# The selective-scan stage of a two-layer network: a loop body of eight sequences instead of two, and two pieces of work at other steps

## The edit

The hardware loop's body holds eight sequences (15 turns and one unrolled body) instead of two; the semaphore counts are scaled to that, and the last loads are left out by sequence rather than by body. On ScalarE the middle part of B and C is made 7 steps after its matmul and not 5: for the second piece of B and C (matmul at step 32) that moves it from step 37, where it stood ahead of the silu of z, to step 39, behind it. GpSimd's low part and the DMAs of the parts follow two steps later too. GpSimd's second product with C moves from the chunk's scan step 10 (behind the input term for the next chunk's first two steps) to scan step 8 (ahead of that input term).

```diff
 STEPS = CH * DS
-PAIR = 2 * STEPS
+SEQS = 8
+BODY = SEQS * STEPS
+CHUNKS = SEQS * CH
...
-def mamba(nc, d, pairs):
+def mamba(nc, d, sequences):
...
         def bodies(eng, body):
 
-            if pairs > 1:
-                with eng.Fori(0, pairs - 1) as i:
-                    body(i, False)
-            body(pairs - 1, True)
+            with eng.Fori(0, sequences // SEQS - 1) as i:
+                body(i, False)
+            body(sequences // SEQS - 1, True)
...
             def body(i, last):
-                for p in range(2):
-                    n = i * 2 + p
-                    more = not (last and p == 1)
+                for p in range(SEQS):
+                    n, j = i * SEQS + p, p % 2
+                    more = not (last and p == SEQS - 1)
...
-                            for kind, e in (USERS.get(st - 8, ("", 0)),):
+                            for kind, e in (USERS.get(st - 10, ("", 0)),):
                                 if kind == "bc":
                                     spill_parts(n + 1, e, False)
-                            for kind, e in (USERS.get(st - 10, ("", 0)),):
+                            for kind, e in (USERS.get(st - 12, ("", 0)),):
                                 if kind == "bc":
                                     load_parts(n + 1, e, False)
...
                         if more:
-                            kind, e = USERS.get(st - 5, ("", 0))
+                            kind, e = USERS.get(st - 7, ("", 0))
                             if kind == "bc":
                                 middle(n + 1, e)
                             if st == SILU_U_AT:
-                                silu_u(n + 1, 1 - p)
+                                silu_u(n + 1, 1 - j)
                             if st == SILU_Z_AT:
-                                silu_z(n + 1, 1 - p)
+                                silu_z(n + 1, 1 - j)
...
             def step(i, k, last):
-                if k % 2 == 0 and not (last and k >= PAIR):
+                if k % 2 == 0 and not (last and k >= BODY):
                     input_terms(i, k)
                 r = k % DS
-                if r == 12 and not (last and k >= PAIR):
+                if r == 12 and not (last and k >= BODY):
                     times_c(i, k - r, 0)
-                if r == 0 and not (isinstance(i, int) and i == 0 and k == 0) and not (last and k > PAIR):
-                    times_c(i, k - DS, 2)
+                if r == 14 and not (last and k >= BODY):
+                    times_c(i, k - r, 2)
...
-                            kind, e = USERS.get(st - 7, ("", 0))
+                            kind, e = USERS.get(st - 9, ("", 0))
                             if kind == "bc":
                                 low(n + 1, e)
```

More of the change, by code:

```diff
@@ L169, in bodies @@
         def bodies(eng, body):
-            if pairs > 1:
-                with eng.Fori(0, pairs - 1) as i:
-                    body(i, False)
-            body(pairs - 1, True)
+            with eng.Fori(0, sequences // SEQS - 1) as i:
+                body(i, False)
+            body(sequences // SEQS - 1, True)
         def where(k):
-            k %= PAIR
-            return k // STEPS, k % STEPS // DS, k % DS // DB, k % DB
+            return k // STEPS % 2, k % STEPS // DS, k % DS // DB, k % DB
         def filled(i, k):
-            return i * (CH * SG * 16) + (k // DS // 2 + 1) * SG * 16
+            return i * (CHUNKS // 2 * SG * 16) + (k // DS // 2 + 1) * SG * 16
         ctx.callback(clear_semaphores, nc, sems)
@@ L254, in bc_in_dram @@
                 n = 16 * BC_PIECES[c // 2]
-                return s_spill_bc[c // 2], i * (2 * n) + (k // STEPS + 1) * n
+                return s_spill_bc[c // 2], i * (SEQS * n) + (k // STEPS + 1) * n
             def copy4(i, k):
@@ L260, in copy4 @@
                 slot = k // DS % 2
-                used = (s_da, i * PAIR + (k - DS + CREDIT)), (s_dbu, i * (PAIR // 2) + ((k - DS) // 2 + CREDIT))
+                used = (s_da, i * BODY + (k - DS + CREDIT)), (s_dbu, i * (BODY // 2) + ((k - DS) // 2 + CREDIT))
                 for q, (dst, done, full) in enumerate(((delta4, s_spill_d, s_delta4), (du4, s_spill_u, s_du4))):
-                    wait_for(sp, (done[c], i * 32 + (k // STEPS + 1) * 16), used[q])
+                    wait_for(sp, (done[c], i * (SEQS * 16) + (k // STEPS + 1) * 16), used[q])
                     for b in range(SG):
@@ L271, in b_load @@
                 j, c, g, _ = where(k)
-                wait_for(sp, bc_in_dram(i, k), (s_dbu, i * (PAIR // 2) + ((k - DS + RUN) // 2 + CREDIT)))
+                wait_for(sp, bc_in_dram(i, k), (s_dbu, i * (BODY // 2) + ((k - DS + RUN) // 2 + CREDIT)))
                 for b in range(SG):
@@ L280, in c_load @@
                 j, c, _, _ = where(k)
-                wait_for(sp, bc_in_dram(i, k), (s_pmul, i * (4 * CH) + (k // DS * 2 + CREDIT)))
+                wait_for(sp, bc_in_dram(i, k), (s_pmul, i * (2 * CHUNKS) + (k // DS * 2 + CREDIT)))
                 for b in range(SG):
@@ L315, in body @@
             def body(i, last):
-                for p in range(2):
-                    n = i * 2 + p
-                    more = not (last and p == 1)
+                for p in range(SEQS):
+                    n, j = i * SEQS + p, p % 2
+                    more = not (last and p == SEQS - 1)
                     for st in range(STEPS):
                         k = p * STEPS + st
-                        step(i, k, lambda q: not (last and q >= PAIR))
+                        step(i, k, lambda q: not (last and q >= BODY))
                         if more:
@@ L324, in body @@
                             if kind == "v" and e % 2:
-                                spill(n + 1, 1 - p, e // 2, False)
+                                spill(n + 1, 1 - j, e // 2, False)
                             for kind, e in (USERS.get(st - 2, ("", 0)),):
                                 if kind == "bc":
-                                    spill_bc(n + 1, 1 - p, e, False)
-                            for kind, e in (USERS.get(st - 8, ("", 0)),):
+                                    spill_bc(n + 1, 1 - j, e, False)
+                            for kind, e in (USERS.get(st - 10, ("", 0)),):
                                 if kind == "bc":
                                     spill_parts(n + 1, e, False)
-                            for kind, e in (USERS.get(st - 10, ("", 0)),):
+                            for kind, e in (USERS.get(st - 12, ("", 0)),):
                                 if kind == "bc":
@@ L336, in body @@
                         if kind == "o":
-                            if not last:
+                            if not (last and p >= SEQS - 2):
                                 sp.wait_ge(s_of, n * CH + (c + 1 + CREDIT))
-                                load(n + 2, p, c)
+                                load(n + 2, j, c)
                             sp.wait_ge(s_oe, n * CH + (c + 1 + CREDIT))
@@ L346, in _ @@
             bodies(sp, body)
-            sp.wait_ge(s_st, 32 * CH * 2 * pairs + 16)
+            sp.wait_ge(s_st, 32 * CH * sequences + 16)
         @block.tensor
@@ L404, in c_row @@
                 if g == 1 and a == 0:
-                    pe.wait_ge(s_parts[c // 2], i * (2 * 16 * SPLIT) + (k // STEPS + 1) * 16 * SPLIT)
-                pe.wait_ge(s_mul, i * (2 * CH * TIMES) + (k // DS * TIMES + (g - 1) * 2 + a + CREDIT))
+                    pe.wait_ge(s_parts[c // 2], i * (SEQS * 16 * SPLIT) + (k // STEPS + 1) * 16 * SPLIT)
+                pe.wait_ge(s_mul, i * (CHUNKS * TIMES) + (k // DS * TIMES + (g - 1) * 2 + a + CREDIT))
                 t = c * LC + a * HB
@@ L412, in diag @@
                 j, c, _, _ = where(k)
-                pe.wait_ge(s_gate, i * (2 * CH) + (k // DS + CREDIT))
+                pe.wait_ge(s_gate, i * CHUNKS + (k // DS + CREDIT))
                 for a in range(2):
@@ L420, in y_add @@
                 if g == 0:
-                    pe.wait_ge(s_pmul, i * (4 * CH) + (k // DS * 2 + 2 + CREDIT))
+                    pe.wait_ge(s_pmul, i * (2 * CHUNKS) + (k // DS * 2 + 2 + CREDIT))
                 else:
-                    pe.wait_ge(s_mul, i * (2 * CH * TIMES) + (k // DS * TIMES + (g - 1) * 2 + a + 1 + CREDIT))
+                    pe.wait_ge(s_mul, i * (CHUNKS * TIMES) + (k // DS * TIMES + (g - 1) * 2 + a + 1 + CREDIT))
                 for b in range(DB):
@@ L484, in body @@
                     for st in range(STEPS):
-                        step(i, p * STEPS + st, lambda q: not (last and q >= PAIR))
+                        step(i, p * STEPS + st, lambda q: not (last and q >= BODY))
                         if st in users:
@@ L494, in body @@
                             if users[st][0] == "o":
-                                out(n, p, users[st][1])
+                                out(n, j, users[st][1])
                             else:
-                                fill(users[st], n + 1, 1 - p)
```

(65 more changed lines are left out.)

## The program it belongs to

```python
xz = jnp.einsum('bld,ed->ble', xc, in_proj_w)
xm, z = jnp.split(xz, 2, axis=-1)
xpad = jnp.pad(xm, ((0, 0), (d_conv - 1, 0), (0, 0)))
xconv = conv_b + sum((conv_w[:, k] * xpad[:, k:k + L, :] for k in range(d_conv)))
xconv = jax.nn.silu(xconv)
x_dbl = jnp.einsum('bld,ed->ble', xconv, x_proj_w)
dt_raw, Bm, Cm = x_dbl[..., :dt_rank], x_dbl[..., dt_rank:dt_rank + d_state], x_dbl[..., dt_rank + d_state:]
delta = jax.nn.softplus(jnp.einsum('blr,dr->bld', dt_raw, dt_proj_w) + dt_proj_b)
A = -jnp.exp(A_log)

def step(h, inp):
    d_t, B_t, C_t, u_t = inp
    dA = jnp.exp(d_t[:, :, None] * A)
    h = dA * h + d_t[:, :, None] * B_t[:, None, :] * u_t[:, :, None]
    y = jnp.einsum('bds,bs->bd', h, C_t)
    return (h, y)
...
y = ys.swapaxes(0, 1) + xconv * D_p
y = y * jax.nn.silu(z)
return jnp.einsum('bld,md->blm', y, out_proj_w)
```

## Baseline

| what | us or share |
|---|---|
| median of 3 runs | 21640.5 (21634.65 to 21658.7) |
| the profiled execution: its own time, its span | 21658.86, 21657.1 |
| busy over the whole span: TensorE, VectorE, ScalarE, GpSimd | 72%, 83%, 52%, 74% |
| mean of one scan on VectorE, of one exponential on ScalarE | 1.8, 0.9 |
| mean of one input term (two steps), of one product with C on GpSimd | 3.4, 3.2 |
| mean busy share of the DMA engines from 5000 to 9000 us | 0.67 |

### Its profile

One profiled execution on the slowest core, in us unless ns is written; L12 is line 12 of the kernel. 1 busy time (PEld: TensorE's weight loads), 2 busy tenths in 40 slices (PEclk: granted clock), 3 DMA queues, 4 the chain that ended last, 5 costly groups with the idle time before them and its releaser, 6 DMA issues. The chain is left out here.

```text
span 21657.1 us, 234427 instructions
## 1 busy us (share of the span) xinstructions
PE 15552.7 (72%) x59692; PEld 5793.7 (27%) x59692; DVE 17878.6 (83%) x14538; ACT 11283.7 (52%) x14133; POOL 15989.3 (74%) x5612
## 2 busy tenths in 40 slices
PE   6566666666666666666666666666666499999999
PEld 3211111111111111111111111111111155556666
DVE  4399999999999999999999999999999722229998
ACT  6555555555555555555555555555555421115555
POOL 3388888888888888888888888888888732314444
PEclk8766666666666666666666666666666699999999
DMA  4466666666666666666666666666666523323333
GB/s 167 142 161 167 163 166 164 163 165 163 167 166 162 167 162 166 162 164 166 164 166 165 162 166 162 167 163 164 165 164 167 144 86 124 112 72 113 117 117 113
DMA packets 1421733, 3290.49 MB, mean 152 GB/s; under 512 B 293105, under 2 KB 516100, under 8 KB 1377284
## 3 DMA queue, kind: packets, MB, share of 16 engines
q1 hardware_dynamic: 1420548, 3279.76, 58.0%
HBM read 2555.89 MB, written 700.71 MB: 150 GB/s over the span
## 5 line engine op out<-in xcount | busy, mean ns | idle before, releaser
L658 POOL TENSOR_TENSOR dbu<-du,bb 128x1536 f32<-128x1536 f32 x3072 | 10545.8, 3442 | 2103.4 <-DVE h L757 2083.6
L568 ACT ACTIVATE psum_da<-delta,a_neg 128x768 f32<-128x768 f32 x6144 | 5521.7, 903 | 5798.5 <-DVE h L757 5694.6
L757 DVE TENSOR_TENSOR_SCAN h<-psum_da,h,dbu 128x768 f32<-128x768 f32 x4096 | 7225.6, 1799 | 120.2 <-ACT psum_da L568 84.2
L757 DVE TENSOR_TENSOR_SCAN h<-psum_da,dbu 128x768 f32<-128x768 f32 x2048 | 3496.3, 1740 | 943.5 <-ACT psum_da L568 561.1
L425 PE MATMUL psum_y<-h,fold 128*32 128x384 f32 x24576 | 3885.9, 738 | 150.5 <-POOL h L666 150.0
L764 DVE TENSOR_TENSOR h<-h,psum_c 128x1536 f32<-128x1536 f32 x2304 | 3976.2, 1726 | 1.0 <-PE psum_c L408 1.0
L408 PE MATMUL psum_c<-parts,pick 96*128 96x384 bf16 x2304 | 1015.6, 441 | 3990.5 <-DVE h L764 3982.9
L666 POOL TENSOR_TENSOR h<-h,cb 128x1536 f32<-128x1536 f32 x768 | 2438.1, 3175 | 0.0
L1226 PE MATMUL proj_psum<-proj_y,proj_w 128*128 128x384 f32 x6144 | 1991.5, 487 | 17.2 <-ACT proj_y L1303 17.2
L408 PEld LDWEIGHTS psum_c<-parts,pick 96*128 96x128 bf16 x2304 | 233.4, 101 | 6250.7 <-DVE h L764 6194.7
L416 PE MATMUL psum_y<-u,diag_d 128*128 128x384 f32 x1536 | 1115.7, 881 | 528.6 <-DVE z L772 528.6
(11 more groups left out here) (239 smaller groups left out, 20048.7 us busy)
## 6 DMA issues: line engine op xcount, KB each, us to landing
delta<-delta_spill SPq DMA_DIRECT2D x1536, 384.0 KB, 6.9
du<-delta_spill SPq DMA_DIRECT2D x1536, 384.0 KB, 12.2
bb<-bc_spill SPq DMA_DIRECT2D x6144, 96.0 KB, 2.5
delta_spill<-delta SPq DMA_DIRECT2D x384, 384.0 KB, 5.9
delta_spill<-du SPq DMA_DIRECT2D x384, 384.0 KB, 3.9
cb<-bc_spill SPq DMA_DIRECT2D x1536, 96.0 KB, 2.3
xs<-normed_input SPq DMA_DIRECT2D x640, 192.0 KB, 3.4
norm_x<-in_x SPq DMA_DIRECT2D x64, 1152.0 KB, 13.5
```

What stands on the lines that cost most here:

```text
L568: act.activation(psum_da[k % DA_RING][:, 0:LC], delta4[k // DS % 2][:, b, :], ACT.Exp, scale=a_neg[:, g * DB + b:g * DB + b + 1]).then_inc ...
L658: pool.tensor_tensor(dbu[k // 2 % DBU_RING][:], du4[k // DS % 2][:, b:b + 2, :], spread(bb[g][:], 2, LC), ALU.mult).then_inc(s_dbu, 1)
L757: dve.tensor_tensor_scan(hk[:, 1:LC + 1], psum_da[k % DA_RING][:, 0:LC], dbu[k // 2 % DBU_RING][:, k % 2, :], hk[:, LC:LC + 1] if c else 0 ...
```

## Measured

New time over old: 0.9605, so faster.

| | median us | lowest to highest | ratio to before, 95% interval |
|---|---|---|---|
| before | 21648.5 | 21634.7 to 21658.7 | |
| changed | 20799.6 | 20788.3 to 20805.3 | 0.9605 [0.9593, 0.9617] |

The change takes 849 us away, 3.9%. 20860 us was forecast, with a range of 20770 to 21050.

The account below looks back on a forecast made before the run. VectorE was taken to set the pace in the scan stage, so only its idle time could be won. 21640 - 275 (jumps) - 515 (silu of z) + 10 (30 gained, 40 new waits) = 20860 us, range 20770 to 21050.

Parts of the forecast that it names:

- VectorE sets the pace: Scan stage: VectorE is busy 3709 of 4000 us, so its idle time, 7% of the stage, is what can be won.
- VectorE's wait of 4.43 us would fall to 0.4 us: Silu of z on ScalarE: with the middle part behind it, the exponential starts earlier; 127 sequences x 4.05 us = 515 us less.
- The step that failed: Scan loop's jump back: VectorE stands still about 5.8 us each time; 48 fewer jumps x 5.75 us = 275 us less.
- The rival that a long straight body stalls for its code as the jump does: Scan loop body: only the second term, 515 us, would be left, about 21130 us; no chance given.
- The third step: GpSimd's second product with C, made earlier: takes away VectorE's short waits for the fold into y, perhaps 30 us.
- 40 us of new waits: Scan stage: set against the 30 us gain, since GpSimd will be over 90% busy once the period shrinks.
- The feared slower outcome: GpSimd's product ahead of its input term: VectorE waits 3.16 us in 384 chunks, 1213 us, about 22070 us; doubted, no chance given.

## Afterwards

### Why the prediction was right, and where it was right for a wrong reason

The kernel was forecast to lose 780 us and lost 849 us; it ended at 20799.6 us, inside 20770 to 21050. That VectorE sets the pace and only its idle time can be won held: its busy time over the whole run hardly moved (17879 and 17849 us), while in the stretch from 5000 to 9000 us it rose from 3709 to 3938 of 4000 us, since more of the work falls into the same time. But the sum came out in part by luck, because errors in its terms offset each other: the scan stage lost 932 us, 152 more than the sum, and a later stage gave 83 back.

**The main cause is the middle part's move.** Done alone it made the kernel before 720 us faster (ratio 0.9666, interval 0.9650 to 0.9682), 85% of the whole effect. It does two things of about equal size.

- On ScalarE it takes a wait for GpSimd of 3.55 us away that stood ahead of the silu of z and its table loads. The prediction said that VectorE's wait of 4.43 us would fall to 0.4 us in 127 sequences, 515 us. In the changed kernel it is 0.36 us, and VectorE's waits for the exponentials fell from 645 to 112 us over the run: 533 us. This term was right in mechanism and size. The move alone gave 356 us of it; the rest came with the longer loop body and GpSimd's earlier product.
- On SyncE it moves the write of the bf16 parts behind the copies of delta and du. The prediction did not see this. In the kernel before, the write waits for GpSimd's low part and held back eight copies of 384 KB. These copies were issued 9.8 us ahead of VectorE's last scans before the jump, and the DMA engines were full (share 1.03 to 1.05) from 9118 to 9134 us, over the jump; two stretches of it, kernel before:

```profile
core 0: us, PE busy (x) PEld busy (x) DVE busy (x) ACT busy (x) POOL busy (x), PEclk, DMA share, GB/s
9126.00:9130.00 4.00, 4.00 (x10) 1.18 (x11) 2.77 (x2) 1.81 (x2) 4.00 (x3) 0.54 1.03 210
9130.00:9134.00 4.00, 2.63 (x8) 0.68 (x4) 0.00 (x0) 0.49 (x1) 4.00 (x2) 1.00 1.04 248
```

  With only SyncE's two transfers of the parts moved, and nothing on the four compute engines, the 62 stalls of 5.8 us went from 357 to 8 us and the kernel became 314 us faster (ratio 0.9854, interval 0.9837 to 0.9870). With the write put back ahead of the copies in the changed kernel with a body of two, it became 1.3% slower again (0.9752 against 0.9621).

**The step that failed: "the loop now jumps 15 times, not 63; 48 x 5.75 us = 275 us less".** The arithmetic holds for the longer body alone: it left 14 stalls, 81 us, and made the scan stage 286 us shorter. But it took the 5.8 us as the fixed price of a jump, while they came from the place of a small write in SyncE's queue. The middle part's move, in the same change, had already taken the stalls away from VectorE at all 62 jumps (3 us of them in all with the move alone). Beside it the body of eight was worth 110 us in the scan stage, by way of ScalarE, whose own stalls at the jump, 3.0 us each, are fewer. It cost 73 us in the last stage, so of the 275 us about 40 are left, and a body of four takes the same time as one of eight (0.9604 and 0.9605). The jump term should have been priced after the other edits, and at the queue state that they leave. The rival that a long straight body stalls for its code as the jump does did not come true in the scan stage: VectorE's waits ahead of a scan with no releaser are 0.4 us in the whole run.

What the engine waits for at the jump is not shown. The page of the profile lists two "instruction" queues among the DMA queues, so a fetch of code is a likely candidate, but their bytes do not tell: 8.68 and 2.05 MB before, 8.68 and 2.20 MB with the middle part's move alone, where the stall is gone, and 6.86 and 8.91 MB in the changed kernel, which jumps less. The Trainium skill, "Runtime: NRT & Kernel Launch", section "Instruction fetch mechanics", says that a taken branch to code outside the two blocks held forces a DMA fetch before execution can go on, and prefers full unrolling for it. The runs agree that an engine can stall at a jump, 5.8 us here, but with only SyncE's transfers in another order, and the same 62 jumps, VectorE's stalls were 8 us in all, 0.13 us a jump. So VectorE's price is not a fixed one of the jump: the order of the transfers around it sets it. ScalarE kept a price of its own: its waits with no releaser were 2.5 us a jump in that kernel and 3.0 us with the whole change but a body of two, and 7.9 us each (419 us in 53 times) when the write stood ahead of the copies again. No run shows the fetch itself.

**The third step, "perhaps 30 us" for GpSimd's earlier second product, was mis-sized.** With that product alone put back the scan stage was 167 us longer and the kernel 0.7% slower (0.9675 against 0.9605). The prediction read only the waits that name the fold into y, 36 us. With the product put back these came to 49 us, with none in the changed kernel, and the waits for the exponentials grew by 114 us. In the timeline a scan waits for an exponential and for the fold together, and where the fold ended last by 0.65 us behind the silu of z the profile still named the exponential; 127 times 0.65 us is 83 of these 114 us, an estimate from the silus looked at. Against it stood 40 us of new waits for GpSimd at over 90%; GpSimd is at 92%, and no such waits came. The feared slower outcome, VectorE waiting 3.16 us for the next chunk's input term in each of 384 chunks, did not show at all: that wait is 25 us in one time, before and after.

**What no term held: the last stage is 83 us longer.** Its source is the same. The lengths go with the size of the scan loop ahead of it: 2111 to 2128 us with bodies of two (six kernels, the kernel before among them), 2179 us with four, 2173 to 2200 us with eight (three kernels). With the changed kernel's eight, TensorE has 13 waits of 1.9 us with no releaser ahead of one group of matmuls (24.5 us), and a mean granted clock of 0.93 instead of 0.97 in the stage, with matmuls busy for 2165 us instead of 2101; with four, VectorE has 13 waits of 5.5 us at another line, and the clock is 0.96. That the place of this stage's code is the cause is argued, not shown: no run shifted that code alone.

By difference, in the scan stage: middle part alone 714 us, then GpSimd's product 109 us (with a body of two), then the body of eight 110 us, together the 932 us but for rounding. The order matters, since the parts share waits.

### What to carry to other kernels

A wait for which the profile shows no releaser, at a loop's jump, need not be a fixed price of the jump: look at the DMA share over it and at what the issuing engine stands in front of just before; one small transfer that waits for a late result, queued ahead of large ones that are ready, can be the cause. Here moving it alone gave 314 us, and a four times longer loop body alone about 220. When a change has several parts, price each against the kernel that the others leave. Where an instruction waits for two engines, read both ends from the timeline before trusting the name in the wait.

### What the runs showed of the hardware that was not expected

- With the same 63 turns and only SyncE's transfers in another order, VectorE's stall at the jump was 5.8 us while the DMA engines were full (share 1.03 to 1.05), and at most 0.6 us where the copies were nearly through (share 0.43 and 0.61 in the two stretches of 4 us at the jump); ScalarE still lost 2.5 us there (157 us in 62 times).
- SyncE runs ahead of the steps by which its work is written down: issuing a transfer two steps later in its list moved it by nothing as long as no wait stood between (ratio 1.0000).
- A stage that was not edited changed by up to 83 us of 2117 with the size of a loop body far ahead of it. 13 waits with no releaser came with it, as many as its own loop has jumps back (14 turns), but they are only 24.5 of the 83 us in the changed kernel; the cause is open.
